# Opening of a transformer kernel: table arithmetic on GpSimd, eight tiles turned by DMA, four norms on VectorE

**Profiler page.** The page is one execution under the profiler, slowest core; times in us unless marked ns, Lnnn a source line. Parts: engine busy times, 40 slices in busy tenths (PEclk is TensorE's granted clock), DMA queues, the critical chain, the costliest instruction groups (busy, mean ns, idle before and its releaser), DMA issues.

```text
span 2797.1 us, 66120 instructions; the slowest of 8 cores (2781.3 to 2797.1 us)
## 1 busy us (share of the span) xinstructions
PE 2670.6 (95%) x24146; PEld 1431.2 (51%) x24514; DVE 980.9 (35%) x1804; ACT 1633.9 (58%) x1928; POOL 1022.4 (37%) x1120
## 2 busy tenths in 40 slices
PE   4998999999999997999999999999999999999999
PEld 3665666566666654444444444544444444444444
DVE  6222234322222232232222213778777622222221
ACT  5898999999999997132333322566555533223332
POOL 5554455544444450231243303333334432232221
PEclk9999999999999999999999999999999999999999
DMA  6244435523123356974566215344436672564220
GB/s 157 39 82 66 76 77 114 101 76 74 36 68 79 89 114 125 250 157 98 113 136 136 76 49 153 104 113 126 110 91 144 123 171 76 118 129 106 80 74 31
DMA packets 292246, 289.39 MB, mean 103 GB/s; under 512 B 207776, under 2 KB 228320, under 8 KB 291808
## 3 DMA queue, kind: packets, MB, share of 16 engines
q1 hardware_dynamic: 265360, 224.01, 30.6%
q0 software_dynamic: 26576, 61.14, 14.6%
HBM read 216.12 MB, written 71.30 MB: 103 GB/s over the span
## 4 chain that ended last, share of the span: by engine, by line
PE 87%; DVE 4%; issue 4%; ACT 2%; DMA 2%; SPq 1%; POOL 1%; DVEq 0%; ACTq 0%; POOLq 0%
PE wide L1204 16%; PE wide L1182 15%; PE bank L1098 11%; PE wide L1078 10%; PE wide L1223 8%; PE bank L1049 7%; PE wide L1238 5%; PE bank L1053 4%; PE bank L1296 3%; PE bank L1058 3%; PE bank L1238 2%; DVE qts L1620 1%; DMA x_res<-xin 1%; PE wide L1268 1%; DVE qsub L1651 1%
## 5 line engine op out<-in xcount | busy, mean ns | idle before, releaser
L1752 ACT ACTIVATE e_sb<-wide 128x1024 bf16<-128x1024 f32 x1024 | 971.1, 1045 | 86.0 <-PE wide L1078 65.4
L1760 ACT ACTIVATE h_sb<-wide,b1f 128x512 bf16<-128x512 f32 x256 | 175.8, 687 | 481.8 <-PE wide L1182 481.8
L1182 PE MATMUL wide<-f_xnT,w1s 128*128 128x512 bf16 x2006 | 445.1, 379 | 2.2
L1204 PE MATMUL wide<-h_sb,w2s 128*128 128x512 bf16 x2006 | 443.4, 379 | 2.2
L1098 PE MATMUL bank<-v_h,e_sb 128*128 128x65 bf16 x8192 | 349.2, 194 | 17.0 <-issue 14.8
L1098 PEld LDWEIGHTS bank<-v_h,e_sb 128*128 128x128 bf16 x8192 | 286.3, 98 | 127.2 <-issue 126.7
L1078 PE MATMUL wide<-q_h,k_h 64*128 64x256 bf16 x4096 | 320.7, 273 | 8.0 <-ACT e_sb L1752 5.3
L1182 PEld LDWEIGHTS wide<-f_xnT,w1s 128*128 128x128 bf16 x2048 | 199.9, 98 | 241.2 <-issue 0.9
L1204 PEld LDWEIGHTS wide<-h_sb,w2s 128*128 128x128 bf16 x2048 | 200.5, 98 | 239.7
L1600 DVE SCALAR_TENSOR_TENSOR f_xt<-wide,f_xt 128x512 f32<-128x512 f32 x128 | 88.6, 692 | 552.9 <-PE wide L1223 483.3
L525 POOL TENSOR_TENSOR rt<-rsw,sin_t 128x512 bf16<-128x512 bf16 x126 | 145.4, 1154 | 360.9 <-DMA rsw<-raw 360.9
(11 more groups left out here) (240 smaller groups left out, 2973.5 us busy)
## 6 DMA issues: line engine op xcount, KB each, us to landing
f_xt<-xs SPq DMA_DIRECT2D x64, 512.0 KB, 4.3
x_res<-xin SPq DMA_DIRECT2D x44, 512.0 KB, 5.6
rsw<-raw SPq DMA_DIRECT2D x512, 32.0 KB
xs<-x_res SPq DMA_DIRECT2D x32, 512.0 KB, 5.0
xs<-f_xt SPq DMA_DIRECT2D x32, 512.0 KB, 4.9
b_xt<-xs SPq DMA_DIRECT2D x32, 512.0 KB, 3.6
xs<-b_xt SPq DMA_DIRECT2D x32, 512.0 KB, 3.1
yout<-f_xt SPq DMA_DIRECT2D x32, 512.0 KB, 4.8
```

Of the source, the lines that this page charges most:

```text
L1182: ins = t.matmul(half[fc % 2], f.w1[s][:, c, fc * 128:(fc + 1) * 128], f.xnT[G % 2][:, c, :], start=(c == 0), stop=(c == NCH - 1))
L1204: ins = t.matmul(half[2 + jc % 2], f.w2[s][fc // 8][:, fc % 8, jc * 128:(jc + 1) * 128], f.h[:, fc, :], start=(fc == 0), stop=(fc == NFC - 1))
L1752: a.activation(e_sb[i % NE][:], wide[i % 3][:].rearrange("p a b -> p (a b)"), AF.Exp, scale=INV_SCALE_A).then_inc(sm["ex"], N("ex", i))
L1760: a.activation(F_[n].h[:, fc, :], half[fc % 2], AF.Gelu, bias=b1f[:, s, fc:fc + 1]).then_inc(sm["hev"], N("hev", (n, G, fc)))
```

**Starting point.**

| what | before |
|---|---|
| time, median of 3 runs | 2795.22 us (2792.93 to 2796.72) |
| profiled execution, its own time | 2798.61 us |
| its span, slowest core | 2797.1 us (cores: 2781.3 to 2797.1) |
| PE busy | 2670.6 us, 95% |
| DVE busy | 980.9 us, 35% |
| ACT busy | 1633.9 us, 58% |
| POOL busy | 1022.4 us, 37% |
| PE's share of the chain that ended last | 87% |

**Computes.**

```python
def attn_a(x, Wq, bq, Wk, bk, Wv, bv, Wo):      # x: layernorm of 16 x 2048 x 1024
    q = (x @ Wq.T + bq).reshape(B, S, 16, 64).transpose(0, 2, 1, 3)
    k = (x @ Wk.T + bk).reshape(B, S, 16, 64).transpose(0, 2, 1, 3)
    v = (x @ Wv.T + bv).reshape(B, S, 16, 64).transpose(0, 2, 1, 3)
    cos, sin = rope_cos_sin(64, S)              # angle = position * 10000**(-i/32)
    q, k = apply_rope(q, cos, sin), apply_rope(k, cos, sin)
    scores = softmax(einsum('bhqd,bhkd->bhqk', q, k) / sqrt(1024))
    out = einsum('bhqk,bhkd->bhqd', scores, v)
    return merge_heads(out) @ Wo.T

x = x + attn_a(layernorm(x), ...)
x = x + ffn(layernorm(x), ...)                  # expert chosen by a router
x = x + linear_attn(layernorm(x), ...)
x = x + ffn(layernorm(x), ...)
```

**Modification.** GpSimd computes the angles and the cosine (`pool_tables`, in place of `dve_tables`), in five parts between the scales of the tiles. Where VectorE had used one fused operation, GpSimd uses two. Tiles 8 to 15 are transposed by DMA from SyncE's queue, from places of their own (`normed`), each when its norm is written, with the swaps of the key and query units between them. The norms of tiles 9, 11, 13 and 15 are applied on VectorE, the others stay on ScalarE. TensorE spreads the tables after the second key unit, and ScalarE copies them between the norms of tiles 10 and 12. VectorE's rotation waits for the eviction of its unit.

```diff
@@ -526,15 +528,56 @@
         g.wait_ge(sm["rop"], last("rop"))
         g.tensor_tensor(dst, rt1[:, i % 2, :], rt2[:, i % 2, :], ALU.add).then_inc(sm["rope"], N("rope", unit))
 
+    def pool_tables(g, part):
+
+        if part == 0:
+            g.wait_ge(sm["tab"], V("tab", "col"))
+
+        def step(ins, key=None):
+            ins.then_inc(sm["tab"], N("tab", key))
+            g.wait_ge(sm["tab"], last("tab"))
+
+        def wrap(lim, cmp, fix):
+            step(g.tensor_single_scalar(tg1[:], tcb[:], float(lim), cmp))
+            step(g.tensor_tensor(tq[:], tq[:], tg1[:], fix))
+
+        if part == 0:
+            step(g.tensor_scalar(ang[:], pos[:], poff[:], fcol[:], ALU.add, ALU.mult))
+            step(g.tensor_scalar(tq[:], ang[:], float(1.0 / (2 * np.pi)), 0.5, ALU.mult, ALU.add))
+            step(g.tensor_copy(tqi[:], tq[:]))
+            step(g.tensor_copy(tq[:], tqi[:]))
+        elif part == 1:
+            step(g.tensor_scalar_mul(tcb[:], tq[:], -TWO_PI_HI))
+            step(g.tensor_add(tcb[:], tcb[:], ang[:]))
+            wrap(np.pi, ALU.is_gt, ALU.add)
+        elif part == 2:
+            wrap(-np.pi, ALU.is_lt, ALU.subtract)
+            step(g.tensor_scalar_mul(tcb[:], tq[:], -TWO_PI_HI))
+            step(g.tensor_add(ang[:], ang[:], tcb[:]))
+        elif part == 3:
+            step(g.tensor_scalar_mul(tq[:], tq[:], -TWO_PI_LO))
+            step(g.tensor_add(ang[:], ang[:], tq[:]))
+            step(g.tensor_scalar(ang[:], ang[:], float(np.pi), float(-np.pi), ALU.min, ALU.max), "ang")
+        else:
+            g.wait_ge(sm["sin"], V("sin", "half"))
+            step(g.tensor_mul(tcb[:], tsh[:], tsh[:]))
+            step(g.tensor_scalar(tcs[:, 0, :], tcb[:], -2.0, 1.0, ALU.mult, ALU.add), "cos")
+
+    def normed(tt):
+
+        if tt < 8:
+            return a_xn[tt % 2][:]
+        return (e_sb[tt - 8][:] if tt < 13 else on[tt - 13][:].rearrange("p c d -> p (c d)") if tt < 15 else a_xn[1][:])
+
     def pool_attn_a(g, n):
         g.dma_start(bv_bc[:], dr["abv"][0:1, :].partition_broadcast(128)).then_inc(sm["bv"], N("bv", n, 16))
-        for tt in range(13):
+        for tt in range(NT):
+            if tt in (0, 2, 4, 5, 9):
+                pool_tables(g, (0, 2, 4, 5, 9).index(tt))
             pool_rstd(g, (n, 0, tt))
         g.wait_ge(sm["sin"], V("sin", 2 * NG - 1))
         pool_rope(g, ("k", 0, 0))
-        for tt in (13, 14):
-            pool_rstd(g, (n, 0, tt))
-        pool_rope(g, ("q", 0, 0), tile=(n, 0, 15))
+        pool_rope(g, ("q", 0, 0))
         pool_rope(g, ("k", 0, 1))
         load_h(g, 1)
         for w in range(NIT * 32):
@@ -544,7 +587,8 @@
                     g.wait_ge(sm["fmm"], V("fmm", ("q", it, NG - 1)))
                     load_h(g, it + 2)
                 if it == 1:
-                    g.wait_ge(sm["lna"], V("lna", (n, 0, NT - 1)))
+                    g.wait_ge(sm["lna"], V("lna", (n, 0, NT - 2)))
+                    g.wait_ge(sm["lnd"], V("lnd", NT - 1))
                     load_w(g, n, "wo", w_o, dr["aWoT"])
             if (it, w % 32) in ((2, 12), (3, 12)):
                 i = it - 2
@@ -809,9 +853,14 @@
             if t == 3:
                 sy.dma_start(bk_c[:], dr["abk_fm"][:]).then_inc(sm["bk"], N("bk", n, 16))
                 sy.dma_start(bq_c[:], dr["abq_fm"][:]).then_inc(sm["bq"], N("bq", n, 16))
-        for unit in FIRST:
-            if unit in ROPED:
-                swap_rows(sy, unit)
+        behind = {9: ("k", 0, 0), 11: ("q", 0, 0), 13: ("k", 0, 1), 15: ("k", 0, 2)}
+        for tt in range(8, NT):
+            sem = "lnd" if tt % 2 else "lna"
+            sy.wait_ge(sm[sem], V(sem, tt if tt % 2 else (0, 0, tt)))
+            turn(sy, xT[tt // 4][:, :, tt % 4 * 128:(tt % 4 + 1) * 128], normed(tt), f"yt{tt}", tt)
+            if tt in behind:
+                swap_rows(sy, behind[tt])
+        swap_rows(sy, ("k", 0, 3))
         for w in range(NIT * 32):
             it = w // 32
             if it in (4, 5) and w % 8 == 5:
@@ -1085,7 +1134,7 @@
         it, G, m = i // NTL, i // 8 % 8, i % 8
         t.wait_ge(sm["ex"], V("ex", i))
         if i == 0:
-            t.wait_ge(sm["tra"], V("tra", (0, 0, NT - 2)))
+            t.wait_ge(sm["tra"], V("tra", (0, 0, 6)))
             t.wait_ge(sm["ones"], V("ones", 1))
         if G == 0 and m % 2 == 0:
             t.wait_ge(sm["fev"], V("fev", ("v", it, m // 2)))
@@ -1103,6 +1152,9 @@
 
     def flipped(e, tt):
 
+        if tt > 7:
+            e.wait_ge(sm[f"yt{tt}"], V(f"yt{tt}", tt))
+            return
         sem = "xtd" if tt > 3 and tt % 2 else "tra"
         e.wait_ge(sm[sem], V(sem, (0, 0, tt)))
 
@@ -1119,31 +1171,17 @@
                 flipped(t, tt)
             pe_unit(t, unit, 0, 8)
 
-        for tt in range(4):
+        for tt in range(8):
             flip_x(tt)
-        pe_tables(t, 0)
-        flip_x(4)
-        pe_tables(t, 1)
-        flip_x(5)
-        pe_tables(t, 2)
         first(("k", 0, 0), 0, 1, 2, 3)
-        flip_x(6)
-        pe_tables(t, 3)
-        flip_x(7)
         first(("v", 0, 0))
-        flip_x(8)
-        flip_x(9)
         first(("q", 0, 0))
-        flip_x(10)
+        first(("k", 0, 1), 4, 5, 6, 7)
+        for b in range(NG):
+            pe_tables(t, b)
         t.wait_ge(sm["sin"], V("sin", 2 * NG - 1))
-        first(("k", 0, 1), 4, 5, 6, 7)
-        flip_x(11)
-        flip_x(12)
         first(("v", 0, 1))
-        flip_x(13)
-        flip_x(14)
         first(("k", 0, 2), 8, 9, 10, 11)
-        flip_x(15)
         first(("k", 0, 3), 12, 13, 14, 15)
         pe_scores(t, 0)
         pe_scores(t, 1)
@@ -1347,38 +1385,6 @@
         pe_ffn(t, 3, 6)
 
 
-    def dve_tables(v, part):
-
...
-        if part == 0:
-            v.wait_ge(sm["frq"], V("frq", "col"))
-            step(v.tensor_copy(fcol[:], half[0][:, 0:1]))
...
-            step(v.scalar_tensor_tensor(tcb[:], tq[:], -TWO_PI_HI, ang[:], ALU.mult, ALU.add))
-            step(v.scalar_tensor_tensor(ang[:], tq[:], -TWO_PI_HI, ang[:], ALU.mult, ALU.add))
...
-
     def dve_stats(v, key, x, ld, ldkey):
 
         i = place(key)
@@ -1435,6 +1441,7 @@
 
         i, sl = ROPED.index(unit), slice(unit[2] * 512, (unit[2] + 1) * 512)
         roped(v, ROPED[i - 2])
+        v.wait_ge(sm["fev"], V("fev", unit))
         v.tensor_tensor(rt1[:, i % 2, :], raw[i % 3][:], cos_t[:, sl], ALU.mult).then_inc(sm["rpd"], N("rpd"))
         v.wait_ge(sm[f"sw{i % 3}"], V(f"sw{i % 3}", unit))
         v.tensor_tensor(rt2[:, i % 2, :], rsw[i % 3][:], sin_t[:, sl], ALU.mult).then_inc(sm["rpd"], N("rpd"))
@@ -1462,7 +1469,7 @@
     def dve_attn_a(v, n):
         for b in range(NG):
             v.memset(poff[32 * b:32 * b + 32, :], float(512 * b)).then_inc(sm["tab"], N("tab"))
-            v.memset(sgn[32 * b:32 * b + 32, :], (-1.0, 1.0)[b % 2]).then_inc(sm["tab"], N("tab"))
+            v.memset(sgn[32 * b:32 * b + 32, :], (-1.0, 1.0)[b % 2]).then_inc(sm["tab"], N("tab", "poff"))
 
         def stats(*tiles):
             for tt in tiles:
@@ -1473,34 +1480,37 @@
             v.tensor_copy(xT[tt // 4][:, :, tt % 4 * 128:(tt % 4 + 1) * 128], flip(6 + tt % 2)
                           ).then_inc(sm["xtd"], N("xtd", (n, 0, tt)))
 
-        v.wait_ge(sm["tab"], last("tab"))
-        for i in range(4):
-            dve_tables(v, i)
-            stats(i)
-        stats(4)
-        dve_tables(v, 4)
-        stats(5, 6, 7, 8, 9)
+        def apply(tt):
+            v.wait_ge(sm["lnr"], V("lnr", (n, 0, tt)))
+            if tt == 15:
+                v.wait_ge(sm["tr"], V("tr", (n, 0, 7)))
+            v.tensor_scalar(normed(tt), x_slot(0, tt)[0][:], rn[:, tt, 0:1], rn[:, tt, 1:2], ALU.mult, ALU.add
+                            ).then_inc(sm["lnd"], N("lnd", tt))
+
+        v.wait_ge(sm["tab"], V("tab", "poff"))
+        v.wait_ge(sm["frq"], V("frq", "col"))
+        v.tensor_copy(fcol[:], half[0][:, 0:1]).then_inc(sm["tab"], N("tab", "col"))
+        stats(0, 1, 2, 3, 4, 5, 6, 7, 8)
         flip_out(5)
-        stats(10)
+        stats(9, 10)
+        flip_out(7)
+        apply(9)
+        stats(11)
         v.wait_ge(sm["bk"], V("bk", n))
         v.wait_ge(sm["bq"], V("bq", n))
         v.wait_ge(sm["bv"], V("bv", n))
         dve_unit(v, ("k", 0, 0))
-        stats(11)
-        flip_out(7)
         stats(12)
+        apply(11)
         dve_unit(v, ("v", 0, 0))
-        flip_out(9)
-        stats(13)
+        stats(13, 14)
+        apply(13)
         dve_unit(v, ("q", 0, 0))
-        stats(14)
+        stats(15)
         dve_unit(v, ("k", 0, 1))
-        flip_out(11)
-        stats(15)
+        apply(15)
         dve_unit(v, ("v", 0, 1))
-        flip_out(13)
         dve_unit(v, ("k", 0, 2))
-        flip_out(15)
         dve_unit(v, ("k", 0, 3))
         for unit in DVE_ROPED:
             dve_rope(v, unit)
@@ -1714,9 +1724,9 @@
     def act_attn_a(a, n):
 
         def tile(tt):
-            if tt > 1:
+            if 1 < tt < 8:
                 a.wait_ge(sm["tr"], V("tr", (n, 0, tt - 2)))
```

(49 more changed lines are left out.)

**Effect.** Change in run time: +0.53%.

The changed kernel takes 2813.88 us (median of 8 runs, 2808.67 to 3251.39), the kernel before 2796.3 us in 8 runs beside them. The ratio is 1.0053, with a 95% interval of 1.0037 to 1.0069: the change costs about 0.0053 x 2796 = 14.8 us. Both medians hold some executions in which one die ran at a lower clock; all ratios here leave those out, and without them the changed kernel's median is 2809.76 us.

A forecast was written before the change was run, and what follows sets the result against it. The prediction took TensorE to bound nearly all but the opening, where VectorE held it. GpSimd, table copies, SyncE's queue and the fourth key group moved 67.7 us to 70 to 73 us: about 4 us lost, 2799 us (2789 to 2808).

The forecast's parts named there:

- That the change moves one instant, the matmuls of a value unit at about 67.7 us, and leaves the work behind it as it is: Opening, TensorE: only the start of these matmuls can move, to 70 to 73 us; later work stays the same.
- That GpSimd would end its last scale at about 50 us: Opening, GpSimd: start at 8 us, 16 tiles of 1.49 us, table steps of 16 us, 2 us wait for sines.
- The 17 steps of arithmetic: Table arithmetic on GpSimd: 20 us at 1.15 us each, taken as 16 us since eleven read one two-operand-size input only.
- That the statistics could run as fast as the tiles land: Opening, VectorE: freed of the table arithmetic, its statistics can keep pace with tiles landing; no size given.
- Tables from 45 us, tile 12's norm by 53 us, the fourth key unit at 63.5 us: Opening, ScalarE to TensorE: table copies last to about 51.5 us, then norm, turns and landing precede the fourth key unit.
- The time of SyncE's queue: SyncE after tile 12's norm: turns 12 to 15 at 1.27 us, one swap's four issues at 0.59 us, 7.4 us together.
- the 3.1 us to landing: Last DMA transpose before the fourth key unit: lands 3.1 us after the queue's issues end at 60.4 us.
- From the fourth key unit to the value unit 6.5 to 9.5 us: Opening's end: matmuls of 1.9 us, eviction, swap and rotation lead from about 63.5 us to 70 to 73 us.
- The unit's eight matmuls: Fourth key unit on TensorE: its matmuls were taken as 1.9 us.
- The way to the other side, cheap one-operand steps on GpSimd and a swap that no longer meets the weight load, so that a wait of 4.91 us shrinks: Opening: everything moves 5 us earlier, giving 2788 us; faster by over 0.2% was given chance 0.20.
- the middle of the forecast for the value unit (71.5 us): Value unit's matmuls on TensorE: forecast to start at 70 to 73 us, in place of 67.7 us.

**Why the prediction was wrong.**

It forecast 2799 us (2789 to 2808), about 4 us lost and most likely within 0.2%; measured were 2813.88 us and a ratio of 1.0053, a loss of 14.8 us, outside the range. That the change would cost time was right, the size was not.

**The main cause.** The table arithmetic, placed on GpSimd, stands between the small operations that give each tile of 128 rows the scale of its norm. With it moved back to VectorE alone the kernel lost 3.4 us instead of 14.8, and TensorE's first query matmul after the opening came at 75.5 us (mean of the cores) instead of 86.6; it was 72.5 before the change. With the arithmetic back on VectorE but as much idle work left on GpSimd the loss returned: ratio 1.0061, 89.7 us. That settles that the occupied GpSimd costs, not late tables.

**That the change moves one instant, the matmuls of a value unit at about 67.7 us, and leaves the work behind it as it is: right.** They came at 82.93 us, 15.3 us later, against 14.8 us in time.

**That GpSimd would end its last scale at about 50 us: wrong, and the step that failed first.** It ended at 60.1 us. Two terms were off. The 17 steps of arithmetic were taken as 16 us; they took 18.7 us, 21.4 us with the hand-overs between them, which the sum left out. Five of the six two-operand steps, in f32, took 1.26 us and not the 1.15 us that GpSimd had taken in bf16 before the change, and five one-operand steps took 1.51 us each, dearer than two operands and not cheaper. And the sum held no wait of GpSimd for VectorE: the statistics of tiles 11 to 15 stood in VectorE's program behind norms that needed GpSimd's scales, and GpSimd waited 4.3 us in all for them (0.81, 0.98, 1.04, 0.41 and 1.10 us). That the statistics could run as fast as the tiles land was true for nine tiles only; then VectorE stood idle for 10.75 us before the copy of tile 5, whose scale was late.

The Trainium skill, "GPSIMD Engine Reference", section 3.1, measures about 2.6 cycles per element for a two-input GpSimd operation, bound by its read port. At the 1.2 GHz of its example 512 elements make an estimate of 1.1 us; the trace had 1.26 us.

**Tables from 45 us, tile 12's norm by 53 us, the fourth key unit at 63.5 us: right in order, 6 us early.** Tile 7's scale ended at 39.4 us and the first key unit started at 42.06 us, so the tables started at 50.80 us, tile 12 was normed at 57.5 us, the key unit started at 69.56 us. With the arithmetic back on VectorE those two key units started at 34.22 and 58.54 us. The time of SyncE's queue, which issues the transposes by DMA, was sized well: 7.4 us were forecast for four of them and one swap of a unit's rows, 7.9 us were measured (59.63 to 67.53 us). It only started late: 4.5 us through the norm, and 2 us more in which the queue was still issuing an earlier swap. One small error went the other way: the forecast added the 3.1 us to landing behind the last issue, but they count from its start, and TensorE started 2.0 us after its end.

**From the fourth key unit to the value unit 6.5 to 9.5 us: a term mis-sized.** The changed kernel took 82.93 - 69.56 = 13.4 us; the kernel before had already taken 13.2 us (54.47 to 67.66 us), which its own timeline would have given. Most of it is the swap of the unit's rows: from the start of the unit's eviction to the first use of the swapped rows 7.95 us went by (73.28 to 81.23 us), 9.4 us before the change (56.54 to 65.96 us). GpSimd issued the next round's weights from 70.99 us, the swap followed from 74.11 us, and its rows landed 5.2 us after the start of its last issue. With tiles 8 to 15 back on TensorE, three cores issued the swap ahead of the weights, and VectorE waited 0.5 us for it, against 3.1 to 8.6 us on the other five. The unit's eight matmuls took 3.54 us and not 1.9: TensorE had waited 8.07 us, and the granted clock was 0.81 between 60 and 70 us and 0.68 between 70 and 80 us, mixes of its levels of 1.2 and 2.4 GHz, where before the change the unit ran at 1.00.

**The way to the other side, cheap one-operand steps on GpSimd and a swap that no longer meets the weight load, so that a wait of 4.91 us shrinks: did not happen.** Five such steps were the dearest of all, and the swap still met the load. VectorE's wait for the swapped rows did shrink, from 7.13 to 5.66 us, and TensorE's ahead of the value unit from 4.91 to 1.84 us, but the unit's slower matmuls, 1.65 us, took that back.

Of 11.4 us between the middle of the forecast for the value unit (71.5 us) and 82.93 us, 6.1 us arose before the fourth key unit and 5.3 us behind it.

**What to carry to other kernels.**

Work moved to a less busy engine is not free where that engine also makes a small result that everything waits for. GpSimd was busy 37% of the span, yet 21.4 us of arithmetic between 16 scales of 1.5 us each put TensorE's first query matmul 11.1 us back. Not all of it came through, as GpSimd had waits that it could fill: with the arithmetic on VectorE it waited 9.5 us for statistics up to tile 5. Behind those waits a microsecond cost about a microsecond: 1.8 us less on GpSimd brought that matmul 2.2 us forward. So look at the gaps between such small results, and take the price of each step from an operation of its type and form. Where engines hand work to each other in program order, a relieved engine gains only as far as its next wait for the loaded one: here VectorE stood idle for 10.75 us in one wait. And where a short transfer on the path lies close to a large one, look at which is issued first.

**What the runs showed of the hardware.**

On GpSimd, 128 x 512 f32, a multiplication by one constant took 1.51 us; the same with a second operation (adding 0.0) took 0.62 us, as did every cast and every step with two constants. A comparison took 1.51 us alone and 1.97 us with the second operation. Operations on scratch data, put into GpSimd's program in the same places, took the same 1.51 us (one of five 1.74 us) and 0.62 us, so it is the form and not the data. VectorE took 0.37 to 0.43 us for the same steps with one constant. The Trainium skill, "GPSIMD Engine Reference", section 4.1 (Engine selection), says that one-input operations on GpSimd run roughly at line rate. The 0.62 us forms come near that; the 1.51 us form is 3.5 to 4 times VectorE's, and there the measurement decides.

A swap of a unit's rows (four DMAs of 32 KB) and the load of the next round's weights (three DMAs of 256 KB) met in the opening. On three cores of the kernel with tiles 8 to 15 back on TensorE the swap was issued first, and VectorE waited 0.5 us for it; on the other five it waited 3.1 to 8.6 us, the longer the later the swap was issued, with one exception (3.7 and 3.1 us). In the changed kernel the rows landed 5.2 us after the start of the swap's last issue, with the DMA engines 69% busy between 70 and 80 us.
